# Attention values, softmax sums and router logits as 32-column products, with weight quantization spread over two engines

**Profile.** One profiled execution on the slowest core, in us unless ns is written; L12 is line 12 of the kernel. 1 busy time (PEld: TensorE's weight loads), 2 busy tenths in 40 slices (PEclk: granted clock), 3 DMA queues, 4 the chain that ended last, 5 costly groups with the idle time before them and its releaser, 6 DMA issues.

```text
span 168.9 us, 3331 instructions
## 1 busy us (share of the span) xinstructions
PE 156.7 (93%) x1044; PEld 110.2 (65%) x1044; DVE 127.8 (76%) x449; ACT 84.7 (50%) x214; POOL 63.6 (38%) x71
## 2 busy tenths in 40 slices
PE   7999999999999999999999899899989968789993
PEld 5874577858674989999999734564424435256663
DVE  0486477987987857899564398766898999999971
ACT  3015958758573743333331046232299625878641
POOL 1222564200400477777774022000000235799730
PEclk9999999999999999999999999999999999999999
DMA  5999900000030587777811400000000000000112
GB/s 160 360 367 344 271 8 0 4 4 0 0 124 0 147 265 214 217 200 192 240 54 50 124 0 2 0 4 0 0 2 0 4 0 0 2 0 0 31 31 62
DMA packets 8656, 14.71 MB, mean 87 GB/s; under 512 B 944, under 2 KB 4144, under 8 KB 8512
## 3 DMA queue, kind: packets, MB, share of 16 engines
q1 hardware_dynamic: 7696, 12.45, 24.0%
q0 software_dynamic: 800, 1.64, 3.2%
q10 hardware_dynamic: 144, 0.43, 0.9%
HBM read 12.15 MB, written 2.36 MB: 86 GB/s over the span
## 4 chain that ended last, share of the span: by engine, by line
PE 56%; DVE 24%; issue 5%; ACT 5%; POOL 5%; DMA 3%; DVEq 0%; POOLq 0%; ACTq 0%
PE psum L853 7%; PE psum L664 5%; PE psum L866 5%; PE psum L681 5%; PE psum L735 4%; PE psum L1058 3%; PE psum L711 3%; DVE hmax L1557 2%; POOL y_tokens L352 2%; PE psum L837 2%; PE psum L762 2%; PE psum L753 2%; PE psum L725 2%; DMA h1T<-y_tokens 2%; DVE st L1125 2%
## 5 line engine op out<-in xcount | busy, mean ns | idle before, releaser
L664 PE MATMUL psum<-ph 128*128 128x512 f16 x152 | 38.9, 379 | 0.7 <-DVE xs L1463 0.3
L322 POOL TENSOR_TENSOR rs<-ve,mhalf 128x4 f32<-128x4 f32 x8 | 8.3, 1034 | 63.7 <-DVE ve L1132 32.5
L664 PEld LDWEIGHTS psum<-ph 128*128 128x128 f16 x152 | 14.4, 100 | 14.1 <-issue 1.0
L339 POOL DMA_INDIRECT xg<-x_tokens,idx x13 | 13.6, 1049 | 14.2 <-DVE idx L1329 10.5
L853 PE MATMUL psum<-xgT,w1t 128*128 128x128 f32 x120 | 16.2, 279 | 0.4 <-issue 0.4
L866 PE MATMUL psum<-w,hT 128*128 x120 | 16.0, 277 | 0.0
L853 PEld LDWEIGHTS psum<-xgT,w1t 128*128 128x128 f32 x120 | 14.6, 192 | 0.8 <-issue 0.7
L866 PEld LDWEIGHTS psum<-w,hT 128*128 128x128 f32 x120 | 14.6, 192 | 0.2
L352 POOL DMA_INDIRECT y_tokens<-xg,tok_of x12 | 13.0, 1081 | 3.7 <-issue 3.4
L1359 DVE TENSOR_SCALAR hT<-psum,w1t 128x128 f32<-128x128 f32 x30 | 9.1, 345 | 6.2 <-PE psum L853 6.1
L401 ACT ACTIVATE xgT<-psum 128x128 f32<-128x128 f32 x15 | 4.2, 278 | 18.1 <-PE psum L845 14.8
(11 more groups left out here) (303 smaller groups left out, 356.8 us busy)
## 6 DMA issues: line engine op xcount, KB each, us to landing
w1t<-in_moe_w1x SPq DMA_DIRECT2D x15, 322.0 KB
pl<-in_pk_l SPq DMA_DIRECT2D x1, 1284.5 KB, 10.1
pf<-in_pk_f SPq DMA_DIRECT2D x1, 560.0 KB, 11.0
xs<-in_x SPq DMA_DIRECT2D x2, 256.0 KB, 4.7
y_tokens<-blank SPq DMA_DIRECT2D x1, 512.0 KB, 12.1
x_tokens<-xn SPq DMA_DIRECT2D x2, 256.0 KB, 2.0
h1T<-y_tokens SPq DMA_DIRECT2D x2, 256.0 KB, 3.4
pa<-in_pk_a ACTq DMA_DIRECT2D x1, 420.0 KB, 3.6
```

The lines of the kernel that those rows point to most:

```text
L339: nc.gpsimd.indirect_dma_start(out=xg[:, t, :], out_offset=None, in_=x_tokens, in_offset=bass.IndirectOffsetOnAxis(ap=idx[:, t:t + 1], axi ...
L664: nc.tensor.matmul(bank[k][:].rearrange("p (a b) -> p a b", b=P), HF("ones"), HF("ones").unsqueeze(1).broadcast_to([P, 4, P]), start=True, ...
```

**Timings so far.**

| | before |
|---|---|
| median of 3 runs | 170.03 us (169.78 to 170.37) |
| the profiled execution's own time | 170.84 us |
| its span | 168.9 us |
| TensorE busy | 156.7 us (93%) |
| VectorE busy | 127.8 us (76%) |
| ScalarE busy | 84.7 us (50%) |
| GpSimd busy | 63.6 us (38%) |
| granted TensorE clock | 1.0 over the whole span |
| chain that ended last | PE 56%, DVE 24%, issue 5%, ACT 5%, POOL 5%, DMA 3% |

**Reference program.**

```python
# step 1: cross attention, 16 heads of 8, 32 context rows
scores = jnp.einsum('bnhd,bmhd->bhnm', q, k) * scale
attn = jax.nn.softmax(scores, axis=-1)
out = jnp.einsum('bhnm,bmhd->bnhd', attn, v).reshape(B, N, IMAGE_DIM)
h = jax.nn.relu(out @ W1 + b1)
return h @ W2 + b2
# step 2: one of 8 experts for each token
logits = x_flat @ w_gate + b_gate
probs = jax.nn.softmax(logits, axis=-1)
route_idx = jnp.argmax(probs, axis=-1)
# step 3: ternary weights, int8 activations (two attentions and an MLP)
# step 4: 4-bit blocks of 16, weights too
scale = jnp.max(jnp.abs(xb), axis=-1, keepdims=True) / 6.0
q = _GRID[jnp.searchsorted(_MID, jnp.abs(xb / scale))] * jnp.sign(xb / scale) * scale
```

**Modification.**

- The four blocks of a pair of tiles go into four groups of 32 output partitions, as products of 32 stationary columns with 256 moving ones, first with a mask (which gives the sums, each repeated over the 8 features of its head) and then with the values. The output comes out transposed. VectorE transposes the sums in 32 x 32 blocks, takes the reciprocals, transposes back and multiplies.
- The W1 products of the first batch stand in and right behind the loop.
- The router's logits are made in the same four groups, the bias first by a product with one row; VectorE transposes them out.
- b2 is added to x at tiles 1 and 2 instead of 4, in two halves.
- Of the weight steps, the division by the scale, the subtraction and the last multiplication are GpSimd's; VectorE keeps the maximum and the addition. The weight transposes move behind the router. The three later ternary matrices move behind the routing.

```diff
-VW = HC * DH + HC
+VW = HC * DH
+PAIR = 2
...
-            sp.dma_start(pl[:], pk_l).then_inc(d_l, 16)
             sp.dma_start(pf[:], pk_f).then_inc(d_f, 16)
+            sp.dma_start(pl[:], pk_l).then_inc(d_l, 16)
...
+            pool.wait_ge(d_f, 16)
+            pool.wait_ge(s["w4_scales"], 1)
+            nc.gpsimd.tensor_tensor(blocks(wv[:]), blocks(pf[:]), spread(winv[:], BLK), ALU.mult).then_inc(s["w4_over"], 1)
+            pool.wait_ge(s["w4_over"], 2)
+            nc.gpsimd.tensor_tensor(wtr[:], wtr[:], wab[:], ALU.subtract).then_inc(s["w4_over"], 1)
+            pool.wait_ge(s["w4_over"], 3)
+            nc.gpsimd.tensor_tensor(blocks(wq4[:]), blocks(wtr[:]), spread(wsl[:], BLK), ALU.mult).then_inc(s["w4_ready"], 1)
             for b in range(B):
                 rstd(1, b)
...
-            for b in range(B):
-                act.wait_ge(s["oT_psum"], HT * (b + 1))
-                evac(half(oT, b), bank[6 + b][:]).then_inc(s["oT_ready"], 1)
...
+            def by_chunk(p, k, stationary):
+
+                for c in range(NC):
+                    mm = nc.tensor.matmul(bank[k + p % 2][c * VW:(c + 1) * VW, 0:PAIR * P], stationary(c),
+                                          exT[:, p % 2 * PAIR:(p % 2 + 1) * PAIR, c * P:(c + 1) * P], start=True, stop=True)
+                return mm
+
+            def exp_sums(p):
+                pe.wait_ge(s["exT_ready"], PAIR * (p + 1))
...
+                by_chunk(p, 4, lambda c: C("vmask")).then_inc(s["sum_psum"], 1)
+
+            def exp_values(p):
+                by_chunk(p, 6, lambda c: vx[:, p * PAIR // HT, c, :]).then_inc(s["o_psum"], 1)
...
-                    keep_clock(2, 0)
+                    pe.wait_ge(d_a2, 16)
+                    hidden(0, 0)
...
-                    for c in range(NC):
-                        mm = nc.tensor.matmul(bank[4 + t % 2][:, c * VW:(c + 1) * VW], tok(exT[:, t % 2], c), vx[:, t // HT, c, :],
-                                              start=True, stop=True)
-                    mm.then_inc(s["o_psum"], 1)
-                if i == T + 3:
-                    keep_clock(3, 0)
-                if i >= 4:
-                    t = i - 4
-                    pe.wait_ge(s["o_ready"], t + 1)
-                    nc.tensor.transpose(tok(bank[6 + t // HT], t % HT), oN[:, t, :], ident).then_inc(s["oT_psum"], 1)
...
-            keep_clock(3, 2)
...
+                if i >= 4 and i % PAIR == 0:
+                    exp_sums(i // PAIR - 2)
+                if i >= 5 and i % PAIR == 1:
+                    exp_values((i - 1) // PAIR - 2)
+            exp_values(T // PAIR - 1)
+            hidden(0, 1)
+            keep_clock(2, 2)
+            hidden(1, 0)
+            hidden(1, 1)
...
+            def router(b):
+                pe.wait_ge(s["xnT_ready"], B + b + 1)
+                for g in range(P // M):
+                    at = slice(g * M, (g + 1) * M)
+                    mm = nc.tensor.matmul(bank[0][at, b * P:(b + 1) * P], pa[:, PK_A["wg"].start:PK_A["wg"].start + M],
+                                          half(xnT, b).rearrange("p (t n) -> p t n", n=P)[:, :, at], start=False, stop=b == B - 1)
+                return mm
...
-            for t in range(T):
-                pe.wait_ge(s["xnT_ready"], B + t // HT + 1)
-                o = bank[0][:, t * E:(t + 1) * E]
-                mm = nc.tensor.matmul(o, tok(xnT, t), A("wg"), start=True, stop=True)
-            mm.then_inc(s["logits_psum"], 1)
-            keep_clock(8, 6)
...
+                if i >= 4 and i % PAIR == 0:
+                    p = i // PAIR - 2
+                    dve.wait_ge(s["sum_psum"], p + 1)
+                    link(v.transpose(sums_T[:], bank[4 + p % 2][:, 0:PAIR * P]))
+                    sums = sums_T[:].rearrange("p (b j d) -> p b j d", j=HC, d=DH)
+                    link(v.reciprocal(inverse[:], sums[:, :, :, 0]))
+                    divisor_done = mark(v.transpose(rd[:, p % 2], inverse[:].unsqueeze(3).broadcast_to([P, PAIR * HT, HC, DH])))
+                if i >= 5 and i % PAIR == 1 or i == T + 2:
+                    p = i // PAIR - 2
+                    dve.wait_ge(s["o_psum"], p + 1)
+                    dve.wait_ge(s["dve_chain"], divisor_done)
+                    v.tensor_tensor(oT[:, p * PAIR * P:(p + 1) * PAIR * P], bank[6 + p % 2][:, 0:PAIR * P], rd[:, p % 2],
+                                    ALU.mult).then_inc(s["oT_ready"], 1)
...
-            link(v.tensor_tensor(wtr[:], wv[:], wab[:], ALU.add))
-            link(v.tensor_tensor(wtr[:], wtr[:], wab[:], ALU.subtract))
-            v.tensor_tensor(blocks(wq4[:]), blocks(wtr[:]), spread(wsl[:], BLK), ALU.mult).then_inc(s["w4_ready"], 1)
+            v.tensor_tensor(wtr[:], wv[:], wab[:], ALU.add).then_inc(s["w4_over"], 1)
...
-            ternary(range(4))
+            ternary(range(1))
             dve.wait_ge(s["logits_psum"], 1)
 
-            link(v.tensor_tensor(lg[:], bank[0][:, 0:T * E].rearrange("p (t e) -> p t e", e=E),
-                                 A("bg").unsqueeze(1).broadcast_to([P, T, E]), ALU.add))
-            link(v.tensor_reduce(lmax[:], lg[:], AX, ALU.max))
+            link(v.transpose(lg[:].rearrange("p t m -> p (t m)"), bank[0][:, 0:T * M]))
+            link(v.tensor_reduce(lmax[:], lg[:, :, 0:E], AX, ALU.max))
...
             embed(0, visT, "b_d2v")
+            ternary(range(1, 4))
```

More of the change, by code:

```diff
@@ L71 @@
 PK_A, WA = columns([("Wq", D), ("Wk", D), ("Wv", D), ("ctxT", B * M), ("ctx4", B * P), ("bq", 1), ("bk", 1),
-                    ("b1", 2), ("g", 4), ("bv", D), ("W1", FF0), ("W2", 2 * D), ("b2", D), ("wg", E), ("bg", E)])
+                    ("b1", 2), ("g", 4), ("bv", D), ("W1", FF0), ("W2", 2 * D), ("b2", D), ("wg", E), ("bg", E), ("zeros", M - E)])
 WA0 = PK_A["W1"].start
-PK_C, WC = columns([("ident", P), ("ones", P), ("blockmask", H), ("vmask", VW), ("iota_m8", E), ("iota_s", SLOT_TILES),
+PK_C, WC = columns([("ident", P), ("ones", P), ("blockmask", H), ("vmask", VW), ("hmask", HC), ("iota_m8", E), ("iota_s", SLOT_TILES),
                     ("iota_e", 1), ("invn", 7), ("round", 1), ("step0", 1), ("sixths", 2), ("token", T), ("spare", SLOT_TILES)])
@@ L131, in build @@
         qT, mx = sb("qT", [P, B * N]), sb("mx", [P, 2, H])
-        sd, ex, exT = sb("sd", [P, 2, H, M]), sb("ex", [P, 2, H * M]), sb("exT", [P, 2, H * M])
-        rd, oN, oT = sb("rd", [P, 2, NC, HC]), sb("oN", [P, T, D]), sb("oT", [P, B * N])
+        sd, ex, exT = sb("sd", [P, 2, H, M]), sb("ex", [P, 2, H * M]), sb("exT", [P, HT, H * M])
+        sums_T, inverse = sb("sums_T", [P, PAIR * P]), sb("inverse", [P, PAIR * HT, HC])
+        rd, oN, oT = sb("rd", [P, 2, PAIR * P]), sb("oN", [P, T, D]), sb("oT", [P, B * N])
         h1T = sb("h1T", [P, B, 2, N])
@@ L142, in signs @@
             return junk[:].bitcast(F16)[:, at.start - first:at.stop - first]
-        lg, lmax = sb("lg", [P, T, E]), sb("lmax", [P, T])
+        lg, lmax = sb("lg", [P, T, M]), sb("lmax", [P, T])
         dif, er = sb("dif", [P, T, E]), sb("er", [P, T, E])
@@ L246, in build @@
         names = ("consts_set tok_ready gates_done kv_psum kbd_ready b2_ready kv_ready bn_done aggr_done var_ready rstd_ready xn_ready xnT_psum xnT_ready "
-                 "q_psum q_ready s_psum s_copied max_ready s_shifted exp_ready exT_psum exT_ready o_psum o_ready oT_psum oT_ready "
+                 "q_psum q_ready s_psum s_copied max_ready s_shifted exp_ready exT_psum exT_ready sum_psum o_psum oT_ready "
                  "ff_hidden_psum ff_hidden_ready ff_psum logits_psum logits_shifted rexp_ready onehot_ready "
@@ L250, in build @@
                  "asum_ready wtot_psum thr_ready signs_ready qw_ready "
-                 "w4_over w4_abs w4_ready w4T_psum w4T_ready "
+                 "w4_scales w4_over w4_abs w4_ready w4T_psum w4T_ready "
                  "xgT_psum xgT_ready h_psum h_ready h_dve_ready y_psum y_ready tok_hot_ready acc_psum x2_ready "
@@ L286, in _ @@
             sp.dma_start(ph[:], pk_h).then_inc(d_h, 16)
+            sp.dma_start(pf[:], pk_f).then_inc(d_f, 16)
             sp.dma_start(pl[:], pk_l).then_inc(d_l, 16)
-            sp.dma_start(pf[:], pk_f).then_inc(d_f, 16)
             sp.wait_ge(s["consts_set"], 2)
@@ L438, in _ @@
                     act.wait_ge(s["exT_psum"], t + 1)
-                    if t >= 2:
-                        act.wait_ge(s["o_psum"], t - 1)
-                    evac(exT[:, t % 2, :], bank[2 + t % 2][:]).then_inc(s["exT_ready"], 1)
-            for b in range(B):
-                act.wait_ge(s["oT_psum"], HT * (b + 1))
-                evac(half(oT, b), bank[6 + b][:]).then_inc(s["oT_ready"], 1)
-                if b == 0:
-                    act.wait_ge(s["w4_over"], 1)
-                    nc.scalar.activation(wab[:], wv[:], ACT.Abs, scale=2.0 ** 22).then_inc(s["w4_abs"], 1)
+                    if t >= HT:
+                        act.wait_ge(s["o_psum"], (t - HT) // PAIR + 1)
+                    evac(exT[:, t % HT, :], bank[2 + t % 2][:]).then_inc(s["exT_ready"], 1)
```

(107 more changed lines are left out.)

**Forecast.** TensorE was taken to limit the old loop, VectorE and the copy-to-exponential chain the new one. Terms -1.5 - 0.6 - 1.7 - 0.85 + 0.4 + 0.4 = -3.85 us gave 166.0 us, range 163.8 to 169.2.

**Effect.** Change in run time: -1.4%.

| | before | after |
|---|---|---|
| median | 170.03 us (169.78 to 170.99, 5 runs) | 168.65 us (166.77 to 168.69, 5 runs) |
| ratio to before | | 0.9864, 95% interval 0.9819 to 0.9909 |
| the profiled execution's own time | 170.84 us | 168.12 us |
| its span | 168.9 us | 166.3 us |
| TensorE busy | 156.7 us | 151.8 us |

The kernel is faster by 1.4%, 2.3 us.

What follows compares the result with a forecast made beforehand.

Steps and rivals of the forecast that it cites:

- The columns run side by side: Attention loop: the four 32-column groups overlap, so products take about 0.5 us a tile instead of 0.96.
- the strongest way to a slower kernel: Attention loop: column groups run one after another, +0.75 us a tile, +6 in all, 174 us; chance of slower 0.09.
- The loop falls to 1.95 us a tile, bound by VectorE and the copy chain, -1.5 us: Attention loop: limit moves to VectorE and copy, maximum, GpSimd subtraction, exponential; -1.5 us over five tiles.
- The path behind the last tile gets 0.6 us shorter: Behind the last tile: transpose and ScalarE's output copy go, two VectorE transposes come; -0.6 us.
- Half of the W1 products hidden ahead of the last tile's output, -1.7: End of loop: half of the W1 products (3.43 us) move into the wait for the last exponential; -1.7 us.
- The router's products behind the last half shrink, -0.85: Router: 1.68 us shrink to about 0.4, -1.0, of which the longer transposing read of the logits takes back 0.15.
- GpSimd's weight steps hold the norm by 0 to 0.8 us, +0.4: Near the first variance: three GpSimd steps of about 2.5 us each may end late and delay the norm; +0.4 us.
- The weight transposes between router and routing, +0.4: Between router and routing: the weight transposes now sit there and add about 0.4 us.

**Why the prediction was right on the direction and too large in size.**

The prediction was 166.0 us, 3.85 us off the stages up to the routing. Measured were 2.2 us there, 0.24 of them by an earlier start within its scatter, and a ratio of 0.9864, which is 2.3 us. The cause of the faster kernel is that TensorE's work on the path shrank: half of the W1 products moved into the loop (1.45 us), and the loop itself got 1.10 us shorter, since the products with the exponentials come for pairs of tiles, as four 32-column products that run side by side. With the W1 products alone put back, the kernel took 170.20 us, ratio 1.0004, no faster than before. With the four 32-column products of each group put into one column group it took 178.38 us. Both parts were needed, and so was the split of the weight steps: with these alone back on VectorE it took 170.35 us.

Step by step:

- **The columns run side by side: right.** Eight records of 32 x 256 took 0.57 us in four column groups and 1.84 us in one. The prediction named serial columns as the strongest way to a slower kernel, 174 us at 0.75 us more a tile for these products. The run had 0.88 us more a tile than the kernel before (1.84 instead of 0.96) and took 178.38 us: the right sign, priced too low.
- **The loop falls to 1.95 us a tile, bound by VectorE and the copy chain, -1.5 us: wrong in the limit, off in size.** The loop stayed TensorE's, at 2.06 us a tile, and gave 1.10 us. The prediction priced the products alone, at 0.5 us a tile; they took 0.57, and the full-array scores right behind them took 1.05 us instead of 0.86. Nor did the gain come evenly over five tiles: the first pair's products are due a tile later than the first value products were (0.90 us), the last two intervals were shorter (0.37), and one was 0.17 us longer. In that one TensorE waited 0.33 us for an exponential, behind a GpSimd subtraction that took 1.49 us instead of 1.05 while VectorE added half of b2. The prediction put the move of this addition at nothing; its cost was not tested by itself. The Trainium skill, page "TensorEngine Tiling (Array Packing)", section "Key Properties", says that a change of tiling mode drains TensorE; by that rule the extra 0.2 us is the price of the switch. The trace agrees with the sign, but no run here separates it from other reasons.
- **The path behind the last tile gets 0.6 us shorter: wrong.** It gave 0.07. The two transposes, the reciprocal over 32 columns and the multiplication on VectorE take 0.46 + 0.36 + 0.46 + 0.43 us, 1.71 in all. The W1 products now wait for all of them. Of what the prediction struck out, TensorE's transpose was 0.22 us, and ScalarE's copy (0.60 us) was not on the path: the first batch's W1 products and 0.65 us of products that only keep TensorE active did not wait for it.
- **Half of the W1 products hidden ahead of the last tile's output, -1.7: right in mechanism, 1.45 measured.** With them put back, the stretch from the first scores to W2 was 1.65 us longer.
- **The router's products behind the last half shrink, -0.85: right in mechanism, 0.56 measured.** They took 0.47 us instead of 1.68, 1.21 less. The prediction counted 1.0 there, though its own 1.68 and 0.4 differ by 1.28. And a wait gives part of this back: ScalarE's copy of the second half, 0.61 us, ran beside the first half's products before and is waited for now. VectorE's transposing read took 0.46 us, which the prediction had as 0.15 more than the read before; it is 0.23 more.
- **GpSimd's weight steps hold the norm by 0 to 0.8 us, +0.4: the right engine, the wrong mechanism, and too small.** The norm on GpSimd was not late: its last weight step ended at 41.15 us, and it began with the norm at 41.32. What was held is VectorE. Its scalar operations (TENSOR_SCALAR) on 4 or 64 columns, both sides in SBUF, did not end before GpSimd's step on two SBUF inputs did: the context rounding took 1.86 us instead of 0.25. Other operations from SBUF to SBUF were not held: a reciprocal of 32 columns (0.35 us), a transpose of 256 (0.45), the norm's statistics (0.87) and the scaling of a single column (0.15). The hold cost 0.78 us. With the rounding's result in PSUM it took 0.28 us, but then the variance was held (0.84 instead of 0.17 us) until GpSimd's next step was through; with that step left out as well, the stretch from W2 to the logits was 0.78 us shorter than in the changed kernel. The Trainium skill, page "SBUF — State Buffer", section "Summary: rules for kernel authors", states a rule for such pairs: of a VectorE operation in a 2-port mode and a GpSimd operation, the one that comes second "fully blocks" until the first is finished. The traces agree in the order and in the end: in all five kernels whose traces show a hold, the held operation started second and ended within 0.05 us of GpSimd's. That these operations are in such a mode is not shown by any trace.
- **The weight transposes between router and routing, +0.4: wrong.** They were not on the path; TensorE was through with them and waited for VectorE's one-hot at 49.46 us.
- **Missing from the sum: the router's bias, +0.45.** Its products stood on the path, between the products that only keep TensorE active and the transposes. With them issued earlier and nothing else changed, the stretch from W2 to the logits was 0.45 us shorter.

The missing 1.7 us are thus: loop 0.4, behind the last tile 0.5, W1 0.25, router 0.3, the hold 0.4 and the bias 0.45, less 0.4 for the weight transposes and 0.24 from an earlier start, which lies within the scatter of that start (12.81 to 13.30 us).

What stays open: the stretch behind the logits took 117.15 to 119.15 us in eight traces, and its cause is not known. It hides differences under 1 us in the times of the whole kernel, and any effect of the three ternary matrices that the change moved there. Where the extra 0.2 us of the scores come from, and what the earlier addition of b2 costs, is open too.

**What to carry to other kernels.**

Moving elementwise work to GpSimd gave 1.7 us here, and VectorE lost 0.78 us by being held. Where VectorE has scalar multiplications or additions from SBUF to SBUF on the path beside a GpSimd step, even on four columns, look for ones that end when the GpSimd step ends. Moving one such operation to PSUM handed the wait to the next one. And price a narrow product together with the full-array product behind it, and any product that a fusion adds (here a bias) by the place where it stands in the queue, not by its length.

**What the runs showed of the hardware that was not expected.**

- Four products of 128 x 32 by 256 columns in float32 (eight records) took 0.57 us in four column groups and 1.84 us in one, a factor of 3.2.
- A two-input GpSimd operation on 1,120 float32 columns took 2.10 to 2.57 us, and a VectorE scalar operation (TENSOR_SCALAR) of four columns took 0.84 us instead of 0.17 while it ran. The same kind with one side in PSUM was not held (0.28 and 0.22 us), nor were, from SBUF to SBUF, a reciprocal (0.35), a transpose (0.45) and the norm's statistics (0.87).
- A GpSimd subtraction on 512 columns took 1.49 us instead of 1.05 where a VectorE addition with two SBUF inputs ran beside it.
- VectorE's transpose of 128 x 256 float32 in blocks of 32 took 0.39 to 0.45 us, from PSUM or from a repeated SBUF operand alike.
